# A macaron block on one core: one of two exponentials of the third tile put behind four evacuations

## The chip, the core and the metric

The kernel runs on one core of a Trainium2 chip. Its time is the device time of one execution in microseconds (us), and the number compared is the median over several executions. TensorE does the matrix products into PSUM (8 banks of 128 x 512 float32), VectorE (DVE) and ScalarE (ACT) read PSUM and SBUF, GpSimd (POOL) works on SBUF alone, and SyncE (SP) issues DMAs. Each engine works through its own queue in order; between engines only semaphores set an order.

## The reference

The input is 32 sequences of 256 tokens with 128 channels, so 8192 tokens. Three residual layers follow each other:

```
x = x + 0.5 * ffn(layernorm(x))
x = x + attention(layernorm(x))
x = x + 0.5 * ffn(layernorm(x))
```

`ffn` mixes each token with the one before it (weights `mu_r`, `mu_k`), and gives `sigmoid(xr @ W_r.T) * (relu(xk @ W_k.T)**2 @ W_v.T)`. The attention applies an RMS norm with `gamma`, has 16 heads of 64 channels and a window: a block of 32 queries sees its own block of 32 keys and the block before it,

```
scores = where(mask, q . k / sqrt(64), -1e9)
attn   = softmax(scores)
out    = (attn @ v) * sigmoid(xn @ W_gates + b_gates)
return   concat_heads(out) @ W_out
```

## The kernel before, in words

The 8192 tokens are cut into 16 groups of 512 tokens (`GROUPS`), and each group into 4 tiles of 128 tokens, which the code calls quads. One pass of `each_slot` is a slot `s`; it works on the attention of group `g = s`, while neighbouring stages of other groups (the first `ffn` of groups ahead, the second `ffn` of groups behind) are put between its instructions. Inside a slot the loop `for q in quads` runs over q = 0 to 3. Each engine has its own text for a slot; the order of the work is the order written there, by hand. No planner is involved.

The weights are folded ahead: W_q and W_k of a head become one 128 x 128 matrix (`fold_qk`), W_v and W_out another (`fold_vo`). So a head's queries are `t[h] = fold_qk[h] . z`, its scores are `t` against `z` itself, and its values are `z` too.

What a step q does, engine by engine:

- TensorE: `scores(q)` (L511) adds 16 small products for tile q+1 into `S`, which is banks 0 (own keys) and 1 (keys of the block before). It waits for `s_mask`, since the masks have to stand in `S` first, and in q = 3 also for all query heads of the next group (`s_tev`). Then come the row factors of tile q (`factor`, L338), the output product of the tile before (`output`, L345, 16 matmuls), the two matmuls that add the shift (minus the row maximum) into `S` (L535), and four query heads of the next group (`folded_queries`, L290 to L292, three matmuls each) into banks 2 to 5. `units(q, False)` puts other stages here; in q = 2 these are two sets of four transposes (L253) into the banks of `zT` and `T1`. Then `products(quad)` (L362, L367): 24 matmuls into the same banks 2 to 5. It waits until all four banks have been read by the evacuations of the query heads, that is for `s_tev`. After it comes `units(q, True)`, which in q = 2 is the gates (L284), and then the next `scores`.
- ScalarE: in q = 2 first two normalisations (L611, eight instructions), then `high` (L617, the float16 high part of P for tile q), the exponentials of tile q+1, one for each of the two banks of `S` (L726, signals `s_exp`), the four evacuations `query_out` of the query heads (L582, signals `s_tev`), in q = 2 the copies of `zT` (L574) and `yT` (L559), then `masks` (L708: two instructions that write the masks of the tile after the next into both banks of `S`, signal `s_mask`), and `products_out` (L622, four instructions). In q = 2 the copy of `z` and the exponential of the gates follow (L750, L578).
- VectorE: `maxima(q)` (L1058 to L1067, reads `S`, makes the shift rows), `by_factor` (L850, scales P), `low` (L855, the low part of P), `output_sum` (L859), and `sums(q)` (L1077 to L1089): one reduction for each half of the exponentials, each waiting for its own half's `s_exp`, then a chain of small instructions up to the factor rows, which TensorE uses in the next step. In q = 2 `z_split` (L834, L835) and `gate_sum` (L840) end the step. `gate_sum` frees the bank in which TensorE puts the output product of q = 3.
- GpSimd: `difference` (L1137) of the group ahead waits for `gate_sum` (`s_g`). SyncE's DMAs are not touched by the change.

`scored(s, q)` says that a tile q+1 exists for which scores are made. `heads_of` gives no heads where the group ahead doesn't exist, as in the last slot.

Of the kernel before, what the change touches and what calls it, by code (L numbers as in the profile page):

```python
# [10 lines left out]
QUADS = TILES  # L11
# [38 lines left out]
def macaron(nc, x_in, gamma, w_qkv, w_gates, b_gates, w_out, w_r, w_k, w_v, mu_r, mu_k, consts, out):  # L50
    dt = mybir.dt
    f32, f32r, bf16, f16, i32 = dt.float32, dt.float32r, dt.bfloat16, dt.float16, dt.int32
    ALU, ACT, AX = mybir.AluOpType, mybir.ActivationFunctionType, mybir.AxisListType
# [5 lines left out]
    with ctx:  # L59
        def sb(name, shape, dtype=f32):  # L60
            return ctx.enter_context(nc.sbuf_tensor(name, shape, dtype))

        def sem(name):
            return ctx.enter_context(nc.semaphore(name))
# [29 lines left out]
        P = [sb(f"P{i}", [128, 2, HQ]) for i in range(2)]  # L94
# [33 lines left out]
        S = ps[:, 0:2, :]  # L128
# [4 lines left out]
        def work(q, kind):  # L133
# [9 lines left out]
        s_scores, s_shiftrows, s_shift, s_exp, s_mask = (  # L143
            sem(n) for n in ("s_scores", "s_shiftrows", "s_shift", "s_exp", "s_mask"))
# [19 lines left out]
        def group(s):  # L164
            return 0 <= s < GROUPS

        def scored(s, q):

            return 0 <= QUADS * s + q + 1 < QUADS * GROUPS
# [4 lines left out]
        def heads_of(s, q):  # L174

            ahead = 2 if q == 3 else 1
            return (ahead, [4 * ((q + 1) % 4) + j for j in range(4)]) if group(s + ahead) else (ahead, [])
# [371 lines left out]
        def _(act):  # L549
# [7 lines left out]
            def turned(bank, layer, gg):  # L557
                act.wait_ge(s_yTp[layer], gg + 1)
                act.activation(yT[layer][:, :, 1:], ps[:, bank, :].rearrange("p (b n) -> p b n", b=2),  # L559
                               ACT.Copy).then_inc(s_yT[layer], 1)  # L560

            def relu(bank, layer, gg):
                act.wait_ge(s_kp[layer], gg + 1)
                act.activation(kact[layer][:, :], ps[:, bank, :], ACT.Relu).then_inc(s_relu[layer], 1)

            def tanh(bank, layer, gg):
                if gg > 0:
                    act.wait_ge(s_x[layer], gg)
                act.wait_ge(s_rp[layer], gg + 1)
                act.activation(tanh_r[layer][:, :], ps[:, bank, :], ACT.Tanh, scale=0.5).then_inc(s_th[layer], 1)  # L570

            def turned_z(bank, gg):
                act.wait_ge(s_zTp, gg + 1)
                act.activation(zT[gg % 2][:, WINDOW:], ps[:, bank, :], ACT.Copy).then_inc(s_zT, 1)  # L574

            def gate_exp(gg):
                act.wait_ge(s_g, gg + 1)
                act.activation(gate[gg % 2][:, :, :], gate[gg % 2][:, :, :], ACT.Exp, scale=-1.0).then_inc(s_gexp, 1)  # L578

            def query_out(bank, gg, h):  # L580
                act.wait_ge(s_t, HEADS * gg + h + 1)
                act.activation(t[gg % 2][:, h, :], ps[:, bank, :], ACT.Copy).then_inc(s_tev, 1)  # L582
# [23 lines left out]
            def normalise(call, which, dst, gg, done):  # L606
                act.wait_ge(s_stat, call)
                for i in range(TILES):
                    c = TILES * which + i
                    rows = x[:, bass.ds(TILES * gg + i, 1), :]  # L610
                    op = act.activation(dst[:, i:i + 1, :], rows, ACT.Identity, scale=nscale[:, c:c + 1],  # L611
                                        bias=nbias[:, c:c + 1])
                op.then_inc(done, 1)

            def high(quad):
                act.wait_ge(s_pn, quad + 1)
                act.activation(P_hi[:, :, :], P[quad % 2][:, :, :], ACT.Copy).then_inc(s_phi, 1)  # L617

            def products_out(quad):
                act.wait_ge(s_u, quad + 1)  # L620
                for b in range(4):
                    act.activation(U[:, :, b, :], prod(b).rearrange("p (h q) -> p h q", q=WINDOW),  # L622
                                   ACT.Copy).then_inc(s_uev, 1)
# [78 lines left out]
            def slot(g, s, quads):  # L702
                cur, nxt = s % 2, (s + 1) % 2

                def masks(q):
                    act.wait_ge(s_exp, 2 * (QUADS * g + q) + 4)
                    for i in range(2):
                        op = act.activation(S[:, i, :].rearrange("p (h n) -> p h n", n=WINDOW),  # L708
                                            keys_seen[:, 1 - q % 2, i, :].unsqueeze(1).to_broadcast(
                                                [128, HEADS, WINDOW]), ACT.Copy)  # L710
                    op.then_inc(s_mask, 1)

                for q in quads:
                    quad = QUADS * g + q
                    if q == 2 and group(s + 2):
                        normalise(g + 1, 2, z, g + 2, s_z)
                    if q == 2 and group(s + 3):
                        normalise(g + 1, 0, y[0], g + 3, s_y[0])
                    if q == 3 and group(s - 1):
                        normalise(g + 1, 1, y[1], g - 1, s_y[1])  # L720
                    if group(s):
                        high(quad)
                    if scored(s, q):
                        for i in range(2):
                            act.wait_ge(s_shift, 2 * quad + 3 + i)
                            act.activation(P[(q + 1) % 2][:, i, :], S[:, i, :], ACT.Exp).then_inc(s_exp, 1)  # L726
                    if s < 0:
                        masks(q)
                    ahead, heads = heads_of(s, q)
                    for j, h in enumerate(heads):  # L730
                        query_out(2 + j, g + ahead, h)
                    if q == 2 and group(s + 2):
                        turned_z(WORK_BANK[2, "zT"], g + 2)
                    if q == 2 and group(s + 3):
                        turned(WORK_BANK[2, "T1"], 0, g + 3)
                    if q == 1 and group(s - 2):
                        tanh(WORK_BANK[1, "r2"], 1, g - 2)
                    if q == 3 and group(s - 1):
                        turned(WORK_BANK[3, "T2"], 1, g - 1)
                    if q == 3 and group(s + 3):  # L740
                        relu(WORK_BANK[3, "k1"], 0, g + 3)
                    if s >= 0 and scored(s, q) and scored(s, q + 1):
                        masks(q)
                    if group(s):
                        products_out(quad)
                    if q == 0 and group(s - 2):
                        relu(WORK_BANK[0, "k2"], 1, g - 2)
                    if q == 2 and group(s + 2):
                        act.wait_ge(s_zk, 48 * (g + 2))
                        act.activation(z_parts[:, :, 0, :], z[:, :, :], ACT.Copy).then_inc(s_zhi, 1)  # L750
                        gate_exp(g + 2)
                    if q == 3 and group(s + 3):
                        tanh(WORK_BANK[3, "r1"], 0, g + 3)

            prologue()
            each_slot(slot)
            epilogue()

# [447 lines left out]
```

## Time and profile before

| what | value |
| --- | --- |
| median of 3 runs | 871.14 us (868.79 to 872.61) |
| the profiled execution's own time | 870.4 us |
| its span, first to last instruction | 868.4 us |
| TensorE matmul busy | 825.6 us, 95% |
| VectorE busy | 722.9 us, 83% |
| ScalarE busy | 610.7 us, 70% |
| GpSimd busy | 96.8 us, 11% |
| mean granted TensorE clock | 0.987 |

The profile is of one execution. Busy is the time in which an engine has an instruction under way; the matmuls overlap each other, so a busy TensorE isn't one at its peak. The ends of matmuls are modelled. The page's fourth part follows the chain of work that ended last back from the end, and gives its shares as TensorE 54%, VectorE 33%, ScalarE 10%.

### The profile page before, as it was taken

What the parts mean: (1) busy time and instruction counts of PE and PEld (TensorE: products, weight loads), DVE (VectorE), ACT (ScalarE), POOL (GpSimd) and SP (SyncE); (2) the same over time, 40 slices, a digit from 0 to 9 for tenths busy, and PEclk for the clock granted to TensorE, in tenths of its full rate; (3) what the DMA queues carried; (4) which work ended last, traced back from release to release, by engine and by line L of the source; (5) the groups of instructions that cost most, each with busy time, mean ns of one, the idle gap of its engine ahead of it and who ended that gap; (6) DMA issues with size and microseconds to landing.
All of it is one profiled execution on the core that took longest, in us unless ns stands there. A gap on an engine that the chain in (4) does not pass through costs nothing.

```text
span 868.4 us, 17214 instructions
## 1 busy us (share of the span) xinstructions
PE 825.6 (95%) x6559; PEld 593.0 (68%) x6559; DVE 722.9 (83%) x2109; ACT 610.7 (70%) x1169; POOL 96.8 (11%) x91
## 2 busy tenths in 40 slices
PE   5889999999999999999999999999999999999876
PEld 4656677677767766776776677677667767766555
DVE  6688888888889888888988888898888888888894
ACT  4557868687686868768686876868687686766552
POOL 0000000110111121011112101111210111000000
PEclk9799999999999999999999999999999999999998
DMA  9200000000000000000000000000000000000000
GB/s 269 71 25 1 17 9 1 25 13 24 14 25 1 13 26 13 25 14 25 2 13 25 13 24 14 24 2 13 25 14 25 13 25 1 14 25 13 2 13 25
DMA packets 19185, 20.28 MB, mean 23 GB/s; under 512 B 1952, under 2 KB 13216, under 8 KB 19104
## 3 DMA queue, kind: packets, MB, share of 16 engines
q1 hardware_dynamic: 18384, 19.17, 7.0%
q8 instruction: 53, 0.87, 0.4%
q14 instruction: 28, 0.23, 0.1%
q10 hardware_dynamic: 720, 0.02, 0.0%
HBM read 6.86 MB, written 4.19 MB: 13 GB/s over the span
## 4 chain that ended last, share of the span: by engine, by line
PE 54%; DVE 33%; ACT 10%; issue 2%; DMA 0%; DVEq 0%; ACTq 0%
PE ps L345 13%; PE ps L511 10%; PE ps L362 5%; DVE P L850 4%; DVE m_half L1058 4%; ACT P_hi L617 4%; PE ps L267 4%; PE ps L290 4%; ACT t L582 4%; PE ps L292 4%; PE ps L291 3%; PE ps L260 3%; DVE shift_rows L1067 3%; DVE d_half L1077 3%; PE ps L367 2%
## 5 line engine op out<-in xcount | busy, mean ns | idle before, releaser
L345 PEld LDWEIGHTS ps<-fold_vo,U 128*128 128x128 f32 x2048 | 239.1, 193 | 4.8 <-ACT U L622 1.6
L345 PE MATMUL ps<-fold_vo,U 128*128 128x128 f32 x2048 | 240.9, 276 | 0.4 <-ACT U L622 0.2
L617 ACT ACTIVATE P_hi<-P 128x1024 f16<-128x1024 f32 x64 | 67.7, 1058 | 167.3 <-DVE P L850 167.3
L582 ACT ACTIVATE t<-ps 128x512 f32<-128x512 f32 x256 | 145.1, 603 | 13.0 <-PE ps L292 4.6
L622 ACT ACTIVATE U<-ps 128x512 f32<-128x512 f32 x256 | 132.5, 617 | 15.5 <-PE ps L367 15.5
L1058 DVE TRANSPOSE_TENSOR_REDUCE m_half<-ps 128x16 f32<-128x512 f32 x128 | 89.3, 709 | 52.2 <-PE ps L511 45.9
L511 PE MATMUL ps<-t,zT 128*32 128x512 f32 x1024 | 123.1, 598 | 0.6 <-ACT ps L708 0.6
L855 DVE TENSOR_TENSOR P_lo<-P,P_hi 128x1024 f16<-128x1024 f32 x64 | 78.1, 1221 | 38.6 <-ACT P_hi L617 38.5
L290 PE MATMUL ps<-zT_hi,fold_qk_lo 128*128 128x512 f32 x256 | 101.9, 398 | 1.3 <-ACT fold_vo L603 1.3
L292 PE MATMUL ps<-zT_hi,fold_qk_hi 128*128 128x512 f32 x256 | 101.4, 396 | 0.0
L291 PE MATMUL ps<-zT_lo,fold_qk_hi 128*128 128x512 f32 x256 | 100.8, 394 | 0.0
L1077 DVE TRANSPOSE_TENSOR_REDUCE d_half<-P 128x16 f32<-128x512 f32 x128 | 83.1, 687 | 0.0
L850 DVE TENSOR_TENSOR P<-P,ps 128x1024 f32<-128x1024 f32 x64 | 77.7, 1214 | 0.0
L726 ACT ACTIVATE P<-ps 128x512 f32<-128x512 f32 x128 | 68.4, 586 | 4.6 <-PE ps L535 4.6
L708 ACT ACTIVATE ps<-cst 128x512 f32<-128x512 f32 x126 | 71.1, 611 | 0.1
L1148 POOL TENSOR_TENSOR x<-x,tanh_r 128x512 f32<-128x512 f32 x28 | 35.7, 1275 | 299.4 <-DVE tanh_r L824 165.3
L511 PEld LDWEIGHTS ps<-t,zT 128*32 128x32 f32 x1024 | 26.7, 109 | 56.5 <-issue 51.3
L362 PE MATMUL ps<-P_hi,z_own 32*128 32x512 f16 x512 | 50.2, 379 | 12.1 <-ACT t L582 10.2
L290 PEld LDWEIGHTS ps<-zT_hi,fold_qk_lo 128*128 128x128 f32 x256 | 48.9, 191 | 12.9 <-issue 2.4
L1142 POOL TENSOR_TENSOR kact<-kact 128x512 f32<-128x512 f32 x30 | 31.2, 1041 | 235.8 <-DVE factor_rows L1089 134.6
L292 PEld LDWEIGHTS ps<-zT_hi,fold_qk_hi 128*128 128x128 f32 x256 | 48.7, 190 | 10.9
L291 PEld LDWEIGHTS ps<-zT_lo,fold_qk_hi 128*128 128x128 f32 x256 | 48.8, 191 | 10.7
(120 smaller groups left out, 1194.3 us busy)
## 6 DMA issues: line engine op xcount, KB each, us to landing
z_own<-z_parts SPq DMA_DIRECT2D x16, 256.0 KB, 2.3
out_dram<-x SPq DMA_DIRECT2D x15, 256.0 KB, 2.3
z_prev<-z_parts SPq DMA_DIRECT2D x16, 192.0 KB, 2.6
t<-in_L_attn_W_qkv_dram SPq DMA_DIRECT2D x3, 512.0 KB, 5.8
z_prev<-z_parts SPq DMA_DIRECT2D x16, 48.0 KB, 2.2
x<-in_L_attn_x_dram SPq DMA_DIRECT2D x2, 256.0 KB, 3.7
t<-in_L_attn_W_out_dram SPq DMA_DIRECT2D x1, 512.0 KB, 8.1
cst<-in_constants_dram SPq DMA_DIRECT2D x1, 280.0 KB, 6.0
```

Source lines behind the costliest of these rows:

```text
L290: mm(ps[:, bank, :], fold_qk[1][:, h, :], zT_hi[:, :], start=True, stop=False)
L291: mm(ps[:, bank, :], fold_qk[0][:, h, :], zT_lo[:, :], start=False, stop=False)
L292: mm(ps[:, bank, :], fold_qk[0][:, h, :], zT_hi[:, :], start=False, stop=True).then_inc(s_t, 1)
L345: op = mm(ps[:, bank, 0:128], U[:, h, :, :].rearrange("p b q -> p (b q)"), fold_vo[:, h, :], start=(h == 0), stop=(h == HEADS - 1))
L362: mm(prod(b), sides[i][r, q, low, :], P_hi[r, i, :], start=(low == 0 and i == 0), stop=False)
L511: op = mm(S[32 * j:32 * j + 32, i, :], zT[own][:, keys:keys + 32], t[own][:, :, 32 * b:32 * b + 32], start=False, stop=True, skip_group_ch ...
L582: act.activation(t[gg % 2][:, h, :], ps[:, bank, :], ACT.Copy).then_inc(s_tev, 1)
L617: act.activation(P_hi[:, :, :], P[quad % 2][:, :, :], ACT.Copy).then_inc(s_phi, 1)
L622: act.activation(U[:, :, b, :], prod(b).rearrange("p (h q) -> p h q", q=WINDOW), ACT.Copy).then_inc(s_uev, 1)
L850: dve.tensor_tensor(P[quad % 2][:, :, :], P[quad % 2][:, :, :], ps[:, bank, :].unsqueeze(1).to_broadcast([128, 2, HQ]), ALU.mult).then_inc ...
L1058: op = dve.tensor_reduce(m_half[:, HEADS * i:HEADS * i + HEADS], S[:, i, :].rearrange("p (h n) -> p h n", n=32), AX.X, ALU.max, negate=Tru ...
L1077: op = dve.tensor_reduce(d_half[:, HEADS * i:HEADS * i + HEADS], P[(q + 1) % 2][:, i, :].rearrange("p (h n) -> p h n", n=32), AX.X, ALU.ad ...
```

## The change

The loop over the two exponentials becomes a helper with one of them, `exponentials(q, i)`. In q = 2 of a slot with a group and a tile to be scored (`held`), the helper is called for half 0 at the old place and for half 1 after the four `query_out`. In all other steps both calls stand next to each other, as before. The instruction's wait, operands and signal are the same. In the last slot there are no query heads, so the two exponentials still follow each other there; the order differs in slots 0 to 14.

```diff
             def slot(g, s, quads):
                 cur, nxt = s % 2, (s + 1) % 2
 
+                def exponentials(q, i):
+                    act.wait_ge(s_shift, 2 * (QUADS * g + q) + 3 + i)
+                    act.activation(P[(q + 1) % 2][:, i, :], S[:, i, :], ACT.Exp).then_inc(s_exp, 1)
+
...
+                    held = group(s) and q == 2 and scored(s, q)
                     if scored(s, q):
-                        for i in range(2):
-                            act.wait_ge(s_shift, 2 * quad + 3 + i)
-                            act.activation(P[(q + 1) % 2][:, i, :], S[:, i, :], ACT.Exp).then_inc(s_exp, 1)
+                        exponentials(q, 0)
+                        if not held:
+                            exponentials(q, 1)
                     if s < 0:
                         masks(q)
                     ahead, heads = heads_of(s, q)
                     for j, h in enumerate(heads):
                         query_out(2 + j, g + ahead, h)
+                    if held:
+                        exponentials(q, 1)
```

## Rows read from the trace of the kernel before

**Rows 1.** The page's first part: busy time, share, instructions of each engine.

```profile
PE 825.6 (95%) x6559; PEld 593.0 (68%) x6559; DVE 722.9 (83%) x2109; ACT 610.7 (70%) x1169; POOL 96.8 (11%) x91
```

**Rows 2.** Chain that ended last, slots 7 and 8: start us, us on it, what.

```profile
393.85 1.04 PE ps L362 x16
...
439.12 1.14 DVE P L850
440.27 0.02 issue
440.29 1.06 ACT P_hi L617
441.35 0.97 ACT P L726 x2
442.32 1.96 ACT t L582 x4
444.28 0.14 issue
444.41 1.04 PE ps L362 x16
```

**Rows 3.** Timeline, ScalarE, q = 2 of slot 8: start, duration (us), [idle before <-releaser].

```profile
441.25 1.07 ACT L726 ACTIVATE P<-ps 128x512 f32<-128x512 f32 x2
442.21 2.06 ACT L582 ACTIVATE t<-ps 128x512 f32<-128x512 f32 x4
444.12 0.64 ACT L574 ACTIVATE zT<-ps 128x512 f32<-128x512 f32 x1
445.07 1.18 ACT L708 ACTIVATE ps<-cst 128x512 f32<-128x512 f32 x2
```

**Rows 4.** Timeline, TensorE, the same stretch.

```profile
442.72 0.40 PE L292 MATMUL ps<-zT_hi,fold_qk_hi 128*128 128x512 f32 x1
443.39 0.60 PE L253 MATMUL ps<-cst,y 128*128 128x128 f32 x4
444.41 0.40 PE L362 MATMUL ps<-P_hi,z_own 32*128 32x512 f16 x4 [0.42 <-ACT t L582]
446.81 1.92 PE L511 MATMUL ps<-t,zT 128*32 128x512 f32 x16
449.01 2.17 PE L345 MATMUL ps<-fold_vo,U 128*128 128x128 f32 x18
```

**Rows 5.** Timeline, places without a wait, and with one on the masks.

```profile
456.24 1.02 PE L260 MATMUL ps<-xk,ffn_wT 128*128 128x512 f32 x2
457.19 0.39 PE L362 MATMUL ps<-P_hi,z_own 32*128 32x512 f16 x4
...
760.40 1.12 ACT L708 ACTIVATE ps<-cst 128x512 f32<-128x512 f32 x2
761.57 0.16 PEld L511 LDWEIGHTS ps<-t,zT 128*32 128x32 f32 x8 [0.42 <-ACT ps L708]
```

**Rows 6.** Timeline, VectorE and its reader L535, q = 2 and 3 of slot 8.

```profile
442.72 1.30 DVE L1077 TRANSPOSE_TENSOR_REDUCE d_half<-P 128x16 f32<-128x512 f32 x2
447.09 0.22 DVE L840 TENSOR_TENSOR gate<-ps,gate_bias 128x64 f32<-128x64 f32 x1
447.95 1.58 DVE L1058 TRANSPOSE_TENSOR_REDUCE m_half<-ps 128x16 f32<-128x512 f32 x2 [0.64 <-PE ps L511]
450.31 0.69 DVE L1067 TENSOR_TENSOR shift_rows<-cst,m_turned 128x512 fp32r<-128x512 f32 x1
452.50 0.72 PE L535 MATMUL ps<-shift_rows,blocks_r 128*128 128x512 f32 x2
460.82 1.57 DVE L1058 TRANSPOSE_TENSOR_REDUCE m_half<-ps 128x16 f32<-128x512 f32 x2 [2.12 <-PE ps L511]
```

**Rows 7.** Timeline, the first product of q = 2 in slots 0, 1, 13 and 14.

```profile
92.40 0.40 PE L362 MATMUL ps<-P_hi,z_own 32*128 32x512 f16 x4 [0.17 <-ACT t L582]
140.88 0.40 PE L362 MATMUL ps<-P_hi,z_own 32*128 32x512 f16 x4 [0.65 <-ACT t L582]
747.84 0.40 PE L362 MATMUL ps<-P_hi,z_own 32*128 32x512 f16 x4 [0.79 <-ACT t L582]
796.93 0.40 PE L362 MATMUL ps<-P_hi,z_own 32*128 32x512 f16 x4 [1.23 <-ACT t L582]
```

**Rows 8.** Timeline, GpSimd, in q = 3 of slot 8.

```profile
447.39 1.04 POOL L1137 TENSOR_TENSOR xk<-yT 128x512 f32<-128x512 f32 x1 [9.61 <-DVE gate L840]
```

## The prediction, made before the changed kernel was run

> **What bounds the kernel now.** I read the page's busy shares first. TensorE is busy 95% of the span and VectorE 83% [rows 1], so neither is simply full, and the average doesn't tell what one ScalarE instruction is worth. The next view is the chain that ended last. In the middle of the run it repeats from slot to slot: its first product of q = 2 stands at 393.85 and again at 444.41 [rows 2], a period of 50.56 us. Within a period the chain stays on TensorE from the products of q = 2 through q = 3 and q = 0 to the scores of q = 1. Then it goes over to VectorE (maxima, sums, statistics, maxima again) up to its scaling of P in q = 2, and from there to ScalarE: 1.06 us for the high part, 0.97 us for two exponentials, 1.96 us for four evacuations, then 0.14 us until TensorE starts the products [rows 2]. The reader is to see that both exponentials lie on the chain only because they stand ahead of the evacuations in ScalarE's queue. The products need the evacuations, since those free their banks; they don't need the exponentials. TensorE stands idle for it: 0.42 us until the last evacuation [rows 4]. The timeline shows this wait, 0.42 or 0.43 us, in all eleven slots from 2 to 12; in slots 0, 1, 13 and 14 it is 0.17, 0.65, 0.79 and 1.23 us [rows 7].
>
> **What the change adds and removes.** No instruction is added or removed, no DMA is moved, and SP's and POOL's queues are not touched. In 15 slots (0 to 14) ScalarE's second exponential is moved past four evacuations. In slot 15 nothing differs.
>
> **Part 1, the evacuations get earlier.** Two exponentials take 0.97 us of the chain [rows 2], so one is 0.485 us. The last evacuation ends at 442.21 + 2.06 = 444.27 now [rows 3], and would end at 443.79. It can't be earlier than its own head allows: that head's last matmul starts at 442.72 and ends at 443.12 [rows 4], and one evacuation is about 0.6 us, so 443.12 + 0.6 and a few hundredths for the release, 443.76. Both give about 443.8, and with the 0.14 us of release the products could start at 443.92.
>
> **Part 2, what TensorE does next.** It has two sets of transposes ahead of the products, of which the second ends at 443.39 + 0.60 = 443.99 [rows 4]. Where nothing is waited for, the products start a little before the modelled end of what precedes them: 457.19 against 456.24 + 1.02 = 457.26 [rows 5], so 0.07 us before. That gives 443.92. The gain in the start of the products is 444.41 - 443.92 = 0.49 us. The two limits meet, so no bound is much lower than the other.
>
> The trace shows 0.42 us of idleness there, but that idleness is counted from a modelled end. The Trainium skill (Perfetto Trace Analysis, "Tensor Engine Instruction (MATMUL, LD_WEIGHTS)") says that for TensorE the profiler works the end out from the instruction's size and doesn't observe it. By the bracketed waits the twelve full slots would give 12 x 0.43, about 5.1 us, in place of the 5.9 us below; the starts in rows 5 speak for counting from start to start.
>
> **Part 3, does the gain survive the scores of q = 3?** They start at 446.81 [rows 4], and would start at 446.32. They wait for the masks. ScalarE is busy without a gap from the high part to the masks, and does the same instructions in another order, so the masks stay at 445.07 to 446.25 [rows 3]. Where scores did wait for masks, they started 0.05 us after them: 761.57 against 760.40 + 1.12 = 761.52 [rows 5]. So they are free at 446.30. The margin is 0.02 us: this is the next limit, and it is why I don't expect more than 0.49 us. If each of ScalarE's steps up to the masks lost its overlap with its neighbour (about 0.1 us, since an evacuation of about 0.6 us takes 0.49 us on the chain), the gain would shrink to 0.39 us; if the last exponential cost its place entirely (it waits, then runs alone) the masks would be about 0.25 us late and the gain 0.25 us. I keep 0.49 because the second exponential's input is ready long before, and the shift matmuls of this step end ahead of the query heads.
>
> **Part 4, VectorE gets its second half later.** The exponential would run from about 443.65 to 444.24. The second reduction starts now at about 442.72 + 0.65 = 443.37 [rows 6] and would start at 444.27, 0.90 us later. Behind it in VectorE's queue stand the chain of sums, the factor rows, the split of `zT`, and `gate_sum`; all move by 0.90 us. `gate_sum` now ends at 447.31 [rows 6] and would end at 448.21. TensorE needs its bank at 449.01 - 0.49 = 448.52 [rows 4], so it is in time by 0.3 us. The maxima of q = 3 start now at 447.95 after 0.64 us of idleness [rows 6]; the scores come at 447.46 in the changed kernel, but VectorE is free only at 448.2. Then both halves are there, and the two reductions take 1.30 us together, as two do when neither waits [rows 6], to 449.45. They now end at 447.95 + 1.58 = 449.53. So the shift rows stand at 451.00 - 0.08 = 450.92, and TensorE takes them at 452.50 - 0.49 = 452.01 [rows 6]: 1.1 us to spare. The next maxima (q = 0) start after 2.12 us of idleness [rows 6], which swallows the rest of the delay (0.49 - 0.08 = 0.41 us). From there on VectorE is released by TensorE again, and passes on the whole 0.49 us through q = 1 into the next q = 2. The delay of 0.90 us costs nothing as long as these covers stand; without them it would cost 0.90 - 0.49 = 0.41 us net of the gain.
>
> **The sum.** Slots 1 to 12: 12 x 0.49 = 5.88 us. Slot 0: TensorE waits only 0.17 us there [rows 7], with the 0.07 us of overlap 0.24 us. Slot 13 has one set of transposes fewer, and its products would follow the last evacuation, which then follows its head: 0.45 us. Slot 14 has no transposes at all, so the masks come right behind the exponential and wait for it, and the maxima come close behind the delayed sums; between 0 and 0.49 us, I take 0.2 us, nearer to the lower end since both neighbours are tight there. Together 5.88 + 0.24 + 0.45 + 0.2 = 6.8 us. The profiled execution would go from 870.4 us (span 868.4 us and 2.0 us around it) to 863.6 us. It stands 0.7 us under the median of the runs shown, 871.14 us, from which I get 864.3 us. The bounds of the per-slot gain, 0.39 and 0.50 us in twelve slots, give 5.6 and 6.9 us in sum.
>
> **Rival 1: the gain is caught at the masks or on TensorE.** ScalarE loses some tenths between the head's evacuation and the masks, and the scores of q = 3 wait for them. For it: the margin is 0.02 us by rows 3 and 5. Against it: the queue is without a gap there. At 0.25 us a slot it gives 14 x 0.25 = 3.5 us: 867.6 us. Chance 0.17.
>
> **Rival 2: no gain, since VectorE is held up by GpSimd.** GpSimd's difference is released by `gate_sum` and lies at 447.39 to 448.43 now, beside VectorE's reductions from PSUM [rows 6, 8]. Moved by 0.90 us it lies at 448.29 to 449.33, and VectorE's first small instruction on two SBUF tiles comes at about 449.47. If GpSimd slips by more than 0.14 us and holds VectorE for up to its 1.04 us, the scaling of P in q = 3 is late by that much, and then the high part, the exponentials and evacuations; the products of q = 3 have about 0.5 us to spare behind these, so some 0.5 us a slot is lost again, which is the whole gain: 871 us. The Trainium skill (SBUF — State Buffer, "Who interferes with whom") has a rule for it: a VectorE instruction with two inputs in SBUF and a GpSimd instruction that reads SBUF exclude each other. No row of mine shows such a hold. Chance 0.05.
>
> **Rival 3: slower, VectorE's delay isn't swallowed.** If the delayed sums set the end of q = 3 and q = 0, each slot carries the 0.90 us on, against 0.49 us won: 14 x 0.41 = 5.7 us more, 876.9 us. It decides from the point where the shift rows are late by more than the 1.1 us to spare. For it: VectorE is on the chain for a third of the span. Against it: its two idle stretches in rows 6, 0.64 and 2.12 us, lie just behind the delay. Chance 0.07.
>
> That the change doesn't do what it says is hardly possible: the queue is strictly the written order. I count it under no change with 0.01.
>
> **How the numbers follow.** Forecast 0.70 with its own range 862.6 to 866.6 us (6.8 us less 2, plus 1.5, for the spread of the medians). Rival 1 has 0.17, rival 2 and no effect 0.06, rival 3 0.07. The range from 862.3 to 869.3 us leaves out rival 3, rival 2 and a little of the forecast. A measurement of this kernel can tell about 0.5%, 4.4 us, from no change. Faster by more: the forecast and a quarter of rival 1, 0.74. Within: 0.19. Slower: 0.07.
>
> **What would show it.** Right: in the changed trace the bracketed wait of L362 in q = 2 goes from 0.42 us to nothing in slots 2 to 12; the period of the first product of q = 2 goes from 50.56 to 50.07 us; L1077 in q = 2 shows an idle stretch of about 0.9 us between its two halves; the idle stretch before L1058 is gone in q = 3 and smaller in q = 0, at about 1.7 us; the scores of q = 3 start right behind the masks. Wrong: scores of q = 3 that wait for the masks by tenths (rival 1); a hole in VectorE's chain beside L1137 (rival 2); L535 of q = 3 waiting for the shift rows (rival 3).

## The result, and the profile after

The changed kernel takes 864.75 us (median of 6 runs, 862.53 to 865.90), the kernel before 871.16 us (6 runs). The ratio is 0.9929, with a 95% interval of 0.9908 to 0.9950: faster by 0.7%, clear of no change. Two later sets on other occasions gave 0.9905 (0.9885 to 0.9924) and 0.9940 (0.9925 to 0.9955). The forecast was 864.3 us.

The page of the changed kernel: busy time of the engines, then the chain that ended last, in shares of the span.

```profile
PE 825.8 (96%) x6559; PEld 593.0 (69%) x6559; DVE 721.4 (84%) x2109; ACT 606.9 (70%) x1169; POOL 96.8 (11%) x91
...
PE 83%; DVE 13%; ACT 3%; issue 1%; DMA 0%; DVEq 0%; ACTq 0%
```

The busy times hardly differ from [rows 1], since no work was removed. The chain does differ: TensorE's share goes from 54% to 83%, VectorE's from 33% to 13%, ScalarE's from 10% to 3%. In the middle slots the chain doesn't leave TensorE any more. Its pieces around the products of q = 2 (start, us on the chain, what) follow each other without a gap, where [rows 2] had VectorE and ScalarE. They are of the same slot as the rows ahead of the prediction. Counted from 0 that is slot 7, not 8 as the captions have it ([rows 2] are of slots 6 and 7), and I call it slot 7 from here on.

```profile
441.39 0.88 PE ps L253 x8
442.26 0.98 PE ps L362 x16
443.24 0.43 PE ps L367 x8
443.68 1.00 PE ps L284 x8
444.67 1.85 PE ps L511 x16
```

The timeline of the changed kernel over the same stretch, engine by engine (start, duration, idle time before it and who ended it). In this kernel L707 is the exponential, L712 the masks, L1084 the sum's reduction, L847 `gate_sum`, L1065 the maxima, L1074 the shift rows and L866 `output_sum`.

```profile
439.53 0.58 ACT L707 ACTIVATE P<-ps 128x512 f32<-128x512 f32 x1
440.00 2.05 ACT L582 ACTIVATE t<-ps 128x512 f32<-128x512 f32 x4
441.92 0.63 ACT L707 ACTIVATE P<-ps 128x512 f32<-128x512 f32 x1
443.35 1.18 ACT L712 ACTIVATE ps<-cst 128x512 f32<-128x512 f32 x2
...
440.99 0.40 PE L292 MATMUL ps<-zT_hi,fold_qk_hi 128*128 128x512 f32 x1
441.66 0.60 PE L253 MATMUL ps<-cst,y 128*128 128x128 f32 x4
442.20 0.40 PE L362 MATMUL ps<-P_hi,z_own 32*128 32x512 f16 x4
444.60 1.92 PE L511 MATMUL ps<-t,zT 128*32 128x512 f32 x16
446.80 3.74 PE L345 MATMUL ps<-fold_vo,U 128*128 128x128 f32 x32
...
440.99 0.70 DVE L1084 TRANSPOSE_TENSOR_REDUCE d_half<-P 128x16 f32<-128x512 f32 x1
442.58 0.71 DVE L1084 TRANSPOSE_TENSOR_REDUCE d_half<-P 128x16 f32<-128x512 f32 x1 [0.88 <-ACT P L707]
446.37 0.22 DVE L847 TENSOR_TENSOR gate<-ps,gate_bias 128x64 f32<-128x64 f32 x1
446.50 1.30 DVE L1065 TRANSPOSE_TENSOR_REDUCE m_half<-ps 128x16 f32<-128x512 f32 x2
448.58 0.69 DVE L1074 TENSOR_TENSOR shift_rows<-cst,m_turned 128x512 fp32r<-128x512 f32 x1
450.29 0.71 PE L535 MATMUL ps<-shift_rows,blocks_r 128*128 128x512 f32 x2
```

Against [rows 3, 4, 6]: the evacuations end at 440.00 + 2.05 = 442.05, and the products start at 442.20, without the 0.42 us of idleness, 0.06 us ahead of the modelled end of the transposes (442.26). The evacuations' end plus the 0.14 us of a release (the time from the end of one engine's instruction to the start of the one that waited for it) gives 442.19, so both limits of the prediction's parts 1 and 2 meet here. From the start of the query heads' last matmul (440.99, in the before kernel 442.72) to the first product it is 1.21 us where it was 1.69 us. VectorE waits 0.88 us for the second half, and the idle time before the maxima of q = 3 is gone. `gate_sum` ends at 446.59, and the output product that needs its bank starts at 446.80, 0.21 us later; less a release that leaves 0.07 us. In the kernel before it was 449.01 - 447.31 = 1.70 us.

### The profile page after: what moved, and what is told of

Same layout as the page of the kernel before. It is cut to its first block, busy times and chain, and to the rows that moved or that the text cites. A ratio compares the mean times of both kernels' runs of the same rounds, so it can differ in the third digit from the quotient of the medians.

```text
span 863.4 us, 17214 instructions
## 1 busy us (share of the span) xinstructions
PE 825.8 (96%) x6559; PEld 593.0 (69%) x6559; DVE 721.4 (84%) x2109; ACT 606.9 (70%) x1169; POOL 96.8 (11%) x91
## 4 chain that ended last, share of the span: by engine, by line
PE 83%; DVE 13%; ACT 3%; issue 1%; DMA 0%; DVEq 0%; ACTq 0%
PE ps L345 23%; PE ps L511 12%; PE ps L267 7%; PE ps L362 6%; PE ps L290 6%; PE ps L292 6%; PE ps L291 6%; PE ps L260 3%; PE ps L535 3%; PE ps L367 3%; PE ps L338 3%; PE ps L253 2%; PE ps L284 2%; DVE m_half L1065 1%; DVE P L857 1%
## 5 line engine op out<-in xcount | busy, mean ns | idle before, releaser
L617 ACT ACTIVATE P_hi<-P 128x1024 f16<-128x1024 f32 x64 | 67.7, 1058 | 168.1 <-DVE P L857 168.1
L582 ACT ACTIVATE t<-ps 128x512 f32<-128x512 f32 x256 | 141.1, 603 | 11.1 <-PE ps L292 5.4
L1065 DVE TRANSPOSE_TENSOR_REDUCE m_half<-ps 128x16 f32<-128x512 f32 x128 | 87.2, 702 | 34.0 <-PE ps L511 29.9
L1084 DVE TRANSPOSE_TENSOR_REDUCE d_half<-P 128x16 f32<-128x512 f32 x128 | 84.8, 692 | 13.4 <-ACT P L707 13.4
L707 ACT ACTIVATE P<-ps 128x512 f32<-128x512 f32 x128 | 70.4, 590 | 4.6 <-PE ps L535 4.6
L712 ACT ACTIVATE ps<-cst 128x512 f32<-128x512 f32 x126 | 71.0, 609 | 0.1
L1144 POOL TENSOR_TENSOR xk<-yT 128x512 f32<-128x512 f32 x29 | 30.2, 1041 | 234.7 <-DVE gate L847 165.7
```

Of the source, the lines that this page charges most:

```text
L1065: op = dve.tensor_reduce(m_half[:, HEADS * i:HEADS * i + HEADS], S[:, i, :].rearrange("p (h n) -> p h n", n=32), AX.X, ALU.max, negate=Tru ...
L1084: op = dve.tensor_reduce(d_half[:, HEADS * i:HEADS * i + HEADS], P[(q + 1) % 2][:, i, :].rearrange("p (h n) -> p h n", n=32), AX.X, ALU.ad ...
```

## The experiments

The theory: the products of q = 2 wait for ScalarE's last evacuation, and moving one exponential behind it takes 0.47 us from each slot, until TensorE itself, and right behind it the masks, set the end. VectorE's 0.9 us delay is paid by its spare time. The rivals say that something else brings the gain (the order of single evacuations, or chance), that the masks or VectorE have no effect, or that VectorE's delay has a price. The period of a slot is read from the starts of the high part (L617) in q = 2, ten periods from slot 2 to slot 12: (693.22 - 187.35) / 10 = 50.59 us before and (689.18 - 188.00) / 10 = 50.12 us after.

**The changed kernel again.**

> The changed kernel again, as the control for the others on the same chip. My theory (the gain is the place of one ScalarE instruction on the path, 0.47 us in each of 14 slots): ratio to before 0.992 to 0.994, so about 864.5 us where before has 871. The rival (a lucky set of executions, in which loads landed early or late): a ratio over 0.996.

Measured: 863.26 us, ratio 0.9905 (0.9885 to 0.9924), period 50.12 us. The gain is no chance of the first set.

**The exponential behind two evacuations.**

```diff
                     for j, h in enumerate(heads):
                         query_out(2 + j, g + ahead, h)
+                        if held and j == 1:
+                            exponentials(q, 1)
-                    if held:
+                    if held and not heads:
                         exponentials(q, 1)
```

> In q = 2 the second exponential stands behind two of the four evacuations, in place of all four. My theory says that only the end of the last evacuation counts, since the products wait for all four banks; it still has both exponentials ahead of it, so the wait of 0.42 us is back and the time is that of before, 871 us (within 1 us, ratio 0.999 to 1.001). VectorE's second half comes about 0.9 us later and is swallowed. The rival, that each evacuation moved forward brings its part (TensorE's first products need only the first banks in effect, or the masks and the exponential's overlap matter), gives half of the gain, about 867.8 us, ratio 0.996.

Measured: 870.69 us, ratio 0.9997 (0.9985 to 1.0010), period 50.59 us. Its list of waits (us in total, times, longest) has the old wait whole; the kernel before has 10.2 us there and the changed kernel 4.0 us:

```profile
PE ps L362 <- ACT t L582: 10.3, 19, 1.2
```

Two evacuations moved forward bring nothing, four bring all: only the end of the last one counts.

**Both exponentials behind the evacuations.**

```diff
-                        exponentials(q, 0)
                         if not held:
+                            exponentials(q, 0)
                             exponentials(q, 1)
...
                     if held:
+                        exponentials(q, 0)
                         exponentials(q, 1)
```

> In q = 2 both exponentials stand behind the four evacuations. My theory: the products can't start earlier than in the changed kernel, because TensorE's own transposes end there and the last evacuation follows its head; but ScalarE now idles about 0.5 us while it waits for the heads, so the zT copy and the masks come 0.45 to 0.5 us later, and the scores of q = 3 wait for the masks. The whole gain is lost at the masks: ratio 0.998 to 1.002, about 871 us, with a wait of L511 on L712 of about 0.45 us in q = 3 and VectorE's second reduction about 0.6 us later again. The rival (the evacuations' place is all that counts, the masks have room) gives the time of the changed kernel or less, 864.5 us.

Measured: 872.44 us, ratio 1.0019 (1.0006 to 1.0031), period 50.67 us. Its timeline in slot 7:

```profile
439.90 2.49 ACT L582 ACTIVATE t<-ps 128x512 f32<-128x512 f32 x4
442.29 1.08 ACT L707 ACTIVATE P<-ps 128x512 f32<-128x512 f32 x2
444.19 1.15 ACT L712 ACTIVATE ps<-cst 128x512 f32<-128x512 f32 x2
445.40 1.92 PE L511 MATMUL ps<-t,zT 128*32 128x512 f32 x16 [0.36 <-ACT ps L712]
447.29 0.22 DVE L848 TENSOR_TENSOR gate<-ps,gate_bias 128x64 f32<-128x64 f32 x1
447.65 3.81 PE L345 MATMUL ps<-fold_vo,U 128*128 128x128 f32 x32
```

The four evacuations now take 2.49 us where they took 2.05 us, since they follow their heads. ScalarE loses that time, the masks end 0.43 us later within the step, and TensorE waits for them: the chain has moved from the evacuations to the masks. The whole gain is gone, and 0.08 us a slot more (50.67 us against 50.59 us before). For the rest the rows offer `gate_sum` (L848 here): it ends at 447.51, and the output product starts 0.14 us behind it, which is a release, and takes 3.81 us for 3.74 us. In the changed kernel this bank had 0.07 us to spare. So the change took the one exponential that fitted.

**The second exponential behind the evacuations in every step.**

```diff
-                    held = group(s) and q == 2 and scored(s, q)
+                    held = group(s) and scored(s, q)
```

> The second exponential stands behind the four evacuations in every step, q = 0 to 3. My theory: in q = 0, 1 and 3 TensorE doesn't wait for the evacuations, so nothing is won; the evacuations there follow their heads, so the exponential comes about 2.9 us later in q = 1, and VectorE's sums, statistics and maxima up to the scaling of P in q = 2 are late by about 1.8 us, which has no cover there. Slower: 1.2 to 2.2 us a slot over 14 to 15 slots, 17 to 33 us over the changed kernel, so 882 to 897 us. The rival, that VectorE has slack everywhere since TensorE is the bound now, gives 864 to 866 us.

Measured: 894.98 us, ratio 1.0268 (1.0253 to 1.0284), period 52.03 us, so 1.92 us a slot over the changed kernel. The rows are of q = 1 of slot 7 and of q = 2 behind it:

```profile
443.67 0.59 ACT L707 ACTIVATE P<-ps 128x512 f32<-128x512 f32 x1
444.29 0.71 DVE L1084 TRANSPOSE_TENSOR_REDUCE d_half<-P 128x16 f32<-128x512 f32 x1 [1.79 <-ACT P L707]
...
453.58 0.73 PE L535 MATMUL ps<-shift_rows,blocks_r 128*128 128x512 f32 x2 [0.32 <-DVE shift_rows L1074]
```

VectorE gets its half late in every step, in q = 0 to 3 after waits of 0.36, 1.79, 0.88 and 0.63 us, and in q = 2 TensorE waits for the shift rows. The longest of these waits, in q = 1, lies just where the chain of the kernel before runs on VectorE. The same move that is worth 0.47 us in q = 2 costs 1.92 us a slot in the other three steps together, where it takes nothing off a path; the three were not run apart.

**No second exponential in q = 2.** This kernel leaves out that part of the softmax. The third argument of the helper is the amount of its signal; with 2 the first exponential waits for both shift matmuls and signals for both halves. Against the changed kernel:

```diff
-                        exponentials(q, 0)
+                        exponentials(q, 0, 2 if held else 1)
...
-                    if held:
-                        exponentials(q, 1)
```

> The changed kernel without the second exponential of q = 2 (slots 0 to 15; half 1 of that tile's P keeps old numbers, so this part of the softmax is left out; its signal is given by the first). It shows the most that moving this instruction can bring. My theory: TensorE is the bound in the changed kernel, and the masks have 0.49 us more room here, which nothing uses; the period stays at 50.12 us and the time within 0.7 us of the changed kernel, 863 to 864.5 us, ratio to before 0.990 to 0.992. The rival (the masks' margin of about 0.02 us already costs something, or VectorE's 0.9 us delay does) gives a period shorter by 0.1 us or more, so 861 to 862 us.

Measured: 864.24 us, ratio 0.9923 (0.9898 to 0.9949), period 50.11 us. Without the instruction the kernel's time is no different from that with it behind the evacuations, and in the middle slots its place there costs nothing that the period can tell. At the edges it does cost: here slot 0 takes 48.17 us (48.50 us in the changed kernel) and slot 14 42.61 us (42.91 us), together 0.6 us, which is less than the medians can tell.

**A spare ScalarE copy ahead of the masks.**

```diff
+                    if held and heads:
+                        act.activation(spare[:, 0, 0:256], cst[:, 0:256], ACT.Copy)
                     if s >= 0 and scored(s, q) and scored(s, q + 1):
                         masks(q)
```

> The changed kernel with one spare ScalarE copy of 128x256 (SBUF to SBUF, about 0.3 us of ScalarE's time) ahead of the masks in q = 2 of slots 0 to 14. My theory: the scores of q = 3 stand right behind the masks, with 0.02 us to spare, so nearly all of the 0.3 us comes back each slot: 14 x 0.28 = 3.9 us over the changed kernel, about 868 us, ratio to before 0.995 to 0.997, and L511 waits for L713 in q = 3. The rival (the masks have room) stays at the changed kernel's time.

Measured: 866.49 us, ratio 0.9958 (0.9942 to 0.9973), period 50.39 us, so 0.27 us a slot. Its timeline in slot 7:

```profile
441.66 0.47 ACT L751 ACTIVATE spare<-cst 128x256 f32<-128x256 f32 x1
441.97 1.18 ACT L713 ACTIVATE ps<-cst 128x512 f32<-128x512 f32 x2
443.20 1.92 PE L512 MATMUL ps<-t,zT 128*32 128x512 f32 x16 [0.21 <-ACT ps L713]
```

The copy holds ScalarE for 441.97 - 441.66 = 0.31 us, and 0.27 us of it reach the period. So the masks (L713 here) are a limit a few hundredths away.

**A small spare addition on VectorE.**

```diff
                         gate_sum(WORK_BANK[2, "G"], g + 2)
+                        dve.tensor_tensor(spare[:, 0, 0:256], cst[:, 0:256], cst[:, 256:512], ALU.add)
```

> The changed kernel with one spare VectorE addition of 128x256, two inputs in SBUF (about 0.33 us) behind gate_sum in q = 2, where it lies beside GpSimd's difference. My theory: VectorE's way to the products of q = 3 (scaling of P, high part, exponentials, evacuations) has about 0.43 us to spare, so this costs nothing: 863 to 864.7 us, ratio 0.990 to 0.993. The rival that I named (VectorE and GpSimd hold each other) makes the addition or the difference longer by up to 1.04 us, and the time longer by 0.5 us a slot or more, 870 us and over.

Measured: 867.80 us, ratio 0.9965 (0.9951 to 0.9980), period 50.30 us. That is 0.18 us a slot where I expected nothing. Neither instruction was held long: the addition takes 0.41 us, and GpSimd's difference 1.15 us for 1.04 us. The wait is elsewhere. In q = 3 `output_sum` (L867 here) frees the bank into which TensorE writes the k product of the first `ffn` (L261 here). Its timeline, VectorE and TensorE, in q = 3 of slot 7:

```profile
451.39 0.60 PE L254 MATMUL ps<-cst,y 128*128 128x128 f32 x4
451.54 0.28 DVE L867 TENSOR_TENSOR x<-x,ps 128x128 f32<-128x128 f32 x1
451.96 1.10 PE L261 MATMUL ps<-xk,ffn_wT 128*128 128x512 f32 x2
```

`output_sum` ends at 451.82, and the matmul starts 0.14 us later, which is a release. In the changed kernel the same pair has room:

```profile
453.39 0.28 DVE L866 TENSOR_TENSOR x<-x,ps 128x128 f32<-128x128 f32 x1
453.60 0.60 PE L253 MATMUL ps<-cst,y 128*128 128x128 f32 x4
454.04 1.02 PE L260 MATMUL ps<-xk,ffn_wT 128*128 128x512 f32 x2
```

There it is 454.04 - 453.67 = 0.37 us, and less the 0.14 us of a release 0.23 us to spare. In the kernel before, the distance of the two was 0.85 us in place of 0.37 us. The size follows from the same rows: the k product starts 0.57 us behind the start of the transposes where it was 0.44 us, and its two matmuls, having waited, take 1.10 us for 1.02 us. That is 0.21 us in this slot, near the 0.18 us of the period.

**Three spare additions of 128x512 at the same place.**

```diff
+                        for i in range(3):
+                            dve.tensor_tensor(spare[:, i, :], cst[:, 0:512], cst[:, 128:640], ALU.add)
```

> The changed kernel with three spare VectorE additions of 128x512 at the same place (3 x 0.62 us = about 1.85 us). My theory: VectorE's delay of 0.9 us in the changed kernel is free only because of the spare time behind it, 0.43 us up to the products of q = 3. 1.85 us overruns it by 1.4 us a slot: 14 x 1.4 = 20 us more, about 884 us (879 to 890), ratio 1.009 to 1.02. The rival (VectorE's idle time of about 1.7 us in q = 0 takes it up, since only the end of a slot counts) gives 864 to 867 us.

Measured: 896.34 us, ratio 1.0306 (1.0271 to 1.0341), period 52.62 us, so 2.50 us a slot, where I expected 1.4. The additions took more than I gave them, and the room ahead of them was 0.23 us and not 0.43 us. Their group (ns, least/median/longest):

```profile
L1136 DVE TENSOR_TENSOR spare<-cst x42: 678/681/1532, 96.6 to 780.2; 128x512 f32<-128x512 f32 x42
```

The timeline in slot 7, with GpSimd's difference beside them:

```profile
463.30 2.73 DVE L1136 TENSOR_TENSOR spare<-cst 128x512 f32<-128x512 f32 x3
463.46 1.42 POOL L1147 TENSOR_TENSOR xk<-yT 128x512 f32<-128x512 f32 x1 [10.62 <-DVE gate L848]
```

And its chain of waits, which leaves VectorE at the same `output_sum`:

```profile
463.38 2.65 DVE spare L1136 x3
...
472.92 0.21 DVE x L867
473.13 0.14 issue
473.27 1.10 PE ps L261 x2
```

The additions fill 2.65 us of the chain; less the 0.23 us to spare that gives 2.42 us of the 2.50 us. The 0.08 us that remain are those of a pair that has waited, 1.10 us for 1.02 us, as above. So the rival that VectorE's idle time in q = 0 absorbs any delay falls: the way goes over a bank in q = 3, before that.

**`output_sum` ahead of `z_low`, with the small spare addition and without it.** Both have this edit on VectorE in q = 3; the first is made on the kernel with the small addition, the second on the changed kernel.

```diff
-                    if q == 3 and group(s + 2):
-                        z_low(g + 2)
                     if projected(s, q):
                         output_sum(WORK_BANK[q, "out"], quad - 1)
+                    if q == 3 and group(s + 2):
+                        z_low(g + 2)
```

They ran beside the changed kernel once more:

> The changed kernel as the control for the two below, on the same chip: ratio to before 0.990 to 0.993, period of a slot 50.12 us.

> The kernel with one spare VectorE addition in q = 2 (which had a period of 50.30 us and ratio 0.9965), with VectorE's output_sum of q = 3 put ahead of z_low. My theory after the runs so far: VectorE's cover in q = 3 ends at the bank that output_sum frees for the first ffn's k matmul (L260), not at the shift rows or the high part; there it has 0.24 us to spare in the changed kernel. With output_sum about 0.6 us earlier the addition is free again: period 50.12 us, ratio 0.990 to 0.993. The rival (the addition costs by the scaling of P and ScalarE's way behind it) stays at 50.30 us and 0.9965.

> The changed kernel with output_sum ahead of z_low in q = 3, nothing else. My theory: TensorE is the bound in the middle slots, so the period stays 50.12 us; only slot 0, where L260 waited for output_sum, gets back about 0.28 us. Ratio as the control's within 0.001, TensorE's L260 in q = 3 of slot 0 back to 0.23 us behind the last query matmul (0.46 us in the changed kernel). The rival (VectorE's order still costs something in each slot) gives a period under 50.05 us.

Measured: the changed kernel has 865.40 us, ratio 0.9940 (0.9925 to 0.9955), period 50.14 us. The kernel with the addition and the new order has 865.81 us, ratio 0.9944 (0.9929 to 0.9959), period 50.11 us: the addition is free again, so it did cost by way of that bank. Its rows answer to the pair above, with 0.6 us in between:

```profile
451.74 0.28 DVE L867 TENSOR_TENSOR x<-x,ps 128x128 f32<-128x128 f32 x1
452.65 1.02 PE L261 MATMUL ps<-xk,ffn_wT 128*128 128x512 f32 x2
```

The new order alone gives 864.37 us, ratio 0.9931 (0.9915 to 0.9948), period 50.11 us. The middle slots don't gain, since TensorE sets them. Slot 0 does: from its high part of q = 2 to that of slot 1 it takes 48.26 us, and 48.52 us in the changed kernel of this set. That is a quarter of a microsecond, and the two intervals overlap, so this kernel isn't shown to be faster than the changed one. The pair in its slot 0:

```profile
102.72 0.28 DVE L866 TENSOR_TENSOR x<-x,ps 128x128 f32<-128x128 f32 x1
...
103.31 0.39 PE L292 MATMUL ps<-zT_hi,fold_qk_hi 128*128 128x512 f32 x1
103.54 1.02 PE L260 MATMUL ps<-xk,ffn_wT 128*128 128x512 f32 x2
```

## Why the prediction was right, and where its steps missed

**The path.** Right. The chain lay on both exponentials only by their place in the queue. The wait of 0.42 us is gone, and the two kernels with the exponential behind two evacuations and with no exponential show both halves of it: nothing until the last evacuation moves, everything once it has.

**The size in the middle slots.** 0.49 us was forecast and 0.47 us measured, twelve times: 5.66 us in sum for slots 1 to 12, where 5.88 us stood. Counting from start to start was the better reading: in slot 7 the step from the last head to the products shrank by 0.48 us, while the bracketed idleness was 0.42 us. The Trainium skill (Perfetto Trace Analysis, "Tensor Engine Instruction (MATMUL, LD_WEIGHTS)") says that TensorE's end is computed from the size of the instruction. The trace agrees, as the products start 0.06 us before such an end.

**The masks as next limit.** Right in place and size. The masks end at 443.35 + 1.18 = 444.53, the scores start at 444.60. The spare copy gave back 0.27 us of its 0.31 us, and both exponentials behind the evacuations lost nearly the whole gain there (0.43 us later masks).

**VectorE's delay.** The delay was right: 0.88 us of waiting for the second half, forecast 0.90. The maxima, the shift rows and L535 fell as worked out, with 450.29 - 449.27 = 1.0 us to spare for the last. But two nearer covers were mis-sized or missed. For the bank of `gate_sum` part 4 had "in time by 0.3 us"; it was 0.21 us, and with the 0.14 us of a release, which the step left out, 0.07 us. And the step "1.1 us to spare" overlooked that the delay also passes over `low`, `z_low` and `output_sum`, and that `output_sum` frees the bank of the k product, where 0.23 us were left. In the middle slots both were still enough, and so the sum held, but with far less room than the prediction gave it: that it held at `output_sum` is luck, since no step had looked there.

**Slot 0.** This term missed by its sign: 0.24 us were forecast, and the slot is 0.04 us longer. The trace shows both parts. The first product came 0.24 us earlier against the last query matmul, as worked out. Then, in q = 3, the bank cost it again. Rows of the changed kernel in slot 0:

```profile
104.35 0.39 PE L292 MATMUL ps<-zT_hi,fold_qk_hi 128*128 128x512 f32 x1
104.39 0.28 DVE L866 TENSOR_TENSOR x<-x,ps 128x128 f32<-128x128 f32 x1
104.81 1.10 PE L260 MATMUL ps<-xk,ffn_wT 128*128 128x512 f32 x2
```

`output_sum` ends at 104.67, and L260 starts 0.14 us behind it, 0.46 us after the start of the last query matmul instead of 0.23 us. Putting `output_sum` first gave it back.

**Slots 13 and 14.** 0.45 and 0.2 us were forecast, 0.38 and 0.17 us measured (49.09 to 48.71 us and 43.08 to 42.91 us between high parts). The 0.2 us for slot 14 was picked between two bounds and not worked out; the kernel without the second exponential takes 0.30 us less there, so the instruction's new place does cost most of a full gain. Whether by the masks or by VectorE's sums, which the prediction both named, isn't shown.

**The sum.** -0.04 + 5.66 + 0.38 + 0.17 = 6.2 us measured for the slots, against 6.8 us. The medians differ by 6.4 us. The two profiled executions differ by 5.0 us only (870.4 and 865.44 us), because the changed one reached the high part of q = 2 in slot 0, before anything differs, 1.1 us later (89.38 and 88.28 us). The bounds that the prediction puts on the forecast are a little wider than its own words give: 6.8 us less 2 and plus 1.5 from 871.14 us is 862.8 to 866.3 us.

**The rivals.** Rival 1 (the gain is caught at the masks) didn't happen, though the spare copy shows how near it was. Rival 2 (VectorE and GpSimd hold each other) has its mechanism in this kernel, as the three additions show, but no victim: GpSimd's difference lies beside reductions from PSUM and ends at 447.70, and VectorE's next instruction on two SBUF tiles starts at 447.84. Rival 3 (VectorE's delay is passed on) happened in slot 0, by 0.28 us, at another place than named. The kernel with three additions shows it in every slot.

## What to carry to other kernels

An instruction that is on the chain only because it stands ahead of another in its queue can be put behind it; what this brings is the smaller of its own time on the chain and the distance to what comes next, and both can be read from starts of instructions. Moving it costs its own reader the time that it is moved by, so look for every later wait over which that reader's queue passes, buffers and banks that it frees too, and not only for the next result on the way, and take a release off each distance. Here the nearest cover was 0.07 us where 0.3 us were counted on. The same move is wrong where the engine that it relieves isn't waited for: in the other three steps it cost 1.92 us a slot.

## What the runs showed of the hardware that I had not expected

VectorE and GpSimd held each other up, and always the one that came later waited. In the kernel with three additions, in slot 7, the first addition began 0.16 us ahead of GpSimd's subtraction (463.46) and took 0.68 us, as an addition alone does. The subtraction took 1.42 us in place of 1.04 us, to 464.88. The second addition began while the subtraction was under way, and took 1.53 us:

```profile
463.90 1.53 DVE L1136 TENSOR_TENSOR spare<-cst 128x512 f32<-128x512 f32 x1
```

The third took 0.68 us again. The Trainium skill (SBUF — State Buffer, "Who interferes with whom") says that a VectorE instruction with two inputs in SBUF contends with a GpSimd instruction that reads SBUF, for a port pair that is locked by one at a time. The trace agrees, with the numbers above: the second addition ended 0.55 us behind the subtraction, so most of its 0.68 us of work fits behind the subtraction's end. The small addition, which also came first, kept its 0.41 us, and the subtraction took 1.15 us. The reductions from PSUM beside the same GpSimd instruction stayed at 1.30 us for two.

The stretch ahead of the first slot spreads more than the slots do. The high part of q = 2 in slot 0 started at 85.8 to 89.4 us in twelve profiled executions whose order up to there is the same, while the period of the changed kernel was 50.12 to 50.14 us in three. What goes with it is the granted clock of TensorE between 20 and 40 us. The rows are of the changed kernel (start 89.4 us) and of the one with the spare copy (86.0 us); the last three numbers are the mean granted clock, the DMA share and GB/s:

```profile
20.00:40.00 20.00, 14.97 (x100) 12.20 (x98) 13.12 (x42) 11.18 (x20) 2.08 (x2) 0.74 0.37 105
20.00:40.00 20.00, 14.94 (x103) 11.97 (x100) 14.82 (x52) 11.46 (x21) 2.08 (x2) 0.91 0.37 107
```

Both means lie between the two levels of 1.2 and 2.4 GHz: the clock was at the lower one for part of the stretch. Of the twelve executions four had 0.91 there and started at 85.8 to 86.3 us, two had 0.83 (87.9 and 88.0 us) and six 0.74 (88.3 to 89.4 us). The landing of the W_qkv loads doesn't go with it: 6.6, 7.2 and 5.8 us stand beside starts of 86.0, 88.0 and 88.3 us. So a good part of the scatter of a few microseconds between runs of one kernel comes from ahead of the first slot, and the period is the better measure of a change in the slots.
